# Converting the down-projection weight to bf16 during the gate/up stage, through a DRAM copy

**Profiler page.** The page is one execution under the profiler, slowest core; times in us unless marked ns, Lnnn a source line. Parts: engine busy times, 40 slices in busy tenths (PEclk is TensorE's granted clock), DMA queues, the critical chain, the costliest instruction groups (busy, mean ns, idle before and its releaser), DMA issues.

```text
span 3814.8 us, 34540 instructions; the slowest of 8 cores (3767.2 to 3814.8 us)
## 1 busy us (share of the span) xinstructions
PE 2833.4 (74%) x12377; PEld 1209.9 (32%) x12592; DVE 1392.6 (37%) x2087; ACT 603.7 (16%) x1102; POOL 288.1 (8%) x292
## 2 busy tenths in 40 slices
PE   2287879788888878657598988988886366636666
PEld 0041514242433425113244444434432122212222
DVE  4631313323141313110266767566665122212221
ACT  1113122222213131201011111111111000000000
POOL 0000000000000000011000101000011011101111
PEclk8698989898988989879799999999998677768777
DMA  4230211202020200061756565664652988868885
GB/s 140 78 104 5 68 39 35 71 2 71 4 69 5 68 5 24 22 231 56 182 133 154 129 157 130 146 149 117 149 136 52 235 216 209 211 179 214 210 209 135
DMA packets 630696, 433.42 MB, mean 114 GB/s; under 512 B 8576, under 2 KB 598400, under 8 KB 630144
## 3 DMA queue, kind: packets, MB, share of 16 engines
q1 hardware_dynamic: 612608, 376.65, 37.6%
q0 software_dynamic: 17920, 54.54, 4.9%
HBM read 393.41 MB, written 37.75 MB: 113 GB/s over the span
## 4 chain that ended last, share of the span: by engine, by line
PE 57%; DVE 19%; DMA 10%; issue 8%; SPq 4%; ACT 3%; DVEq 0%; another core or an unknown queue 0%; ACTq 0%; POOLq 0%
PE ps L796 13%; PE ps L699 12%; PE ps L348 7%; PE ps L402 6%; PE ps L449 4%; SPq L66 4%; DVE arena L783 4%; PE ps L466 3%; PE ps L437 3%; DVE arena L484 3%; PE ps L472 3%; DMA d_hT<-arena 2%; PE ps L543 2%; DMA arena<-wqT 2%; PE ps L487 2%
## 5 line engine op out<-in xcount | busy, mean ns | idle before, releaser
L699 PE MATMUL ps<-arena 128*128 128x512 bf16 x4005 | 931.3, 387 | 35.5 <-DVE arena L675 28.4
L796 PE MATMUL ps<-arena 128*128 128x512 bf16 x2007 | 525.1, 425 | 340.7 <-DVE arena L783 337.5
L699 PEld LDWEIGHTS ps<-arena 128*128 128x128 bf16 x4096 | 407.1, 101 | 506.5 <-issue 58.4
L796 PEld LDWEIGHTS ps<-arena 128*128 128x128 bf16 x2048 | 217.6, 107 | 647.9 <-issue 453.4
L348 PE MATMUL ps<-arena 128*128 128x512 bf16 x1504 | 354.0, 388 | 66.7 <-DVE arena L328 63.7
L484 DVE RECIPROCAL arena<-ps 1x512 f32<-1x512 f32 x32 | 107.1, 3345 | 761.3 <-PE ps L466 761.3
L453 ACT ACTIVATE arena<-ps 128x512 bf16<-128x512 f32 x384 | 229.3, 597 | 320.3 <-PE ps L449 310.9
L348 PEld LDWEIGHTS ps<-arena 128*128 128x128 bf16 x1536 | 151.3, 99 | 264.9 <-issue 92.3
L402 PE MATMUL ps<-arena 128*128 128x256 bf16 x2048 | 231.7, 274 | 0.0
L818 DVE TENSOR_TENSOR arena<-arena 128x512 f32<-128x512 f32 x32 | 22.2, 693 | 569.4 <-ACT arena L806 569.4
L402 PEld LDWEIGHTS ps<-arena 128*128 128x128 bf16 x2048 | 203.4, 99 | 27.7
(11 more groups left out here) (70 smaller groups left out, 1832.9 us busy)
## 6 DMA issues: line engine op xcount, KB each, us to landing
arena<-wgu SPq DMA_DIRECT2D x128, 1024.0 KB, 14.0
arena<-wd SPq DMA_DIRECT2D x64, 2048.0 KB, 20.9
arena<-xT SPq DMA_DIRECT2D x4, 4096.0 KB, 16.2
arena<-wkT SPq DMA_DIRECT2D x8, 2048.0 KB, 13.6
arena<-wvT SPq DMA_DIRECT2D x8, 2048.0 KB, 9.5
arena<-wqT SPq DMA_DIRECT2D x8, 2048.0 KB, 9.7
arena<-wpT SPq DMA_DIRECT2D x4, 4096.0 KB, 14.9
d_hT<-arena POOLq DMA_DIRECT2D x128, 128.0 KB, 3.1
```

The costliest lines, as they stand in the source:

```text
L699: tok = E("tensor", lambda e, f=f, tc=tc, bank=bank, gv=gv: e.matmul(ps[bank][:], xnv[:, f, tc * 128:(tc + 1) * 128], gv[:, f, :], start=( ...
L796: tok = E("tensor", lambda e, ic=ic, bank=bank, wdv=wdv: e.matmul(ps[bank][:], wdv[:, ic, :], hTv[:, ic, :], start=(ic == 0), stop=(ic == ...
```

**Starting point.**

| | us |
|---|---|
| median of 3 launches | 3917.87 (3835.99 to 3945.52) |
| profiled launch | 3816.32 |
| its span on the slowest core (core 6) | 3814.8 |
| spans of the 8 cores | 3767.2 to 3814.8 |
| PE busy | 2833.4 (74%) |
| VectorE busy | 1392.6 (37%) |
| ScalarE busy | 603.7 (16%) |
| GpSimd busy | 288.1 (8%) |
| moved by DMA | 433.42 MB, mean 114 GB/s |

**Reference program.**

```python
xn = _layernorm(x, axis=-1)
s = attn(xn, w_atten, w_proj)              # 16 heads, rope, causal
h = silu(xn @ w_gate) * (xn @ w_up)        # 2048 -> 8192
h = sparsify_2to4(h)                       # keep the 2 largest |h| of every 4
x = x + s * silu(h @ w_down)               # 8192 -> 2048
```

**Change tried.** The down weight is converted once, in the gate/up stage: each block `ip` loads one half of a group's `w_down` (2 MB f32, on GpSimd's queue) into one staging tile, VectorE casts it, and GpSimd's queue stores the bf16 copy to a DRAM buffer `d_wdb`. The down-projection loads its weight from `d_wdb` (1 MB a half, 8 KB in a row per partition) without a cast, in both sweeps. To make room, the gate/up staging goes from four tiles to two. The load of h is split in two halves of 4 MB, each waited for by its own matmuls.

```diff
-    gstag2 = [A.alloc(NF * 128) for _ in range(4)]
+    gstag2 = [A.alloc(NF * 128) for _ in range(2)]
+    wdp_st = [A.alloc(NIC * 64)]
+    wdp_bf = [A.alloc(NIC * 32, BF16)]
...
         for qt in range(4):
-            t_gl = kb.dma("sync", gstag2[qt][:].rearrange("p (c d) -> p c d", d=128),
-                          srcw, ["dG0", "dG1", "dG2", "dG3"][qt],
-                          [gstag_free.get(qt)] +
+            qs = (4 * ip + qt) % 2
+            t_gl = kb.dma("sync", gstag2[qs][:].rearrange("p (c d) -> p c d", d=128),
+                          srcw, ["dG0", "dG1"][qs],
+                          [gstag_free.get(qs)] +
...
-            gstag_free[qt] = t_gc
+            gstag_free[qs] = t_gc
...
+        fcw, hw_ = ip // 2, ip % 2
+        srcw = wd[hw_ * (I // 2):(hw_ + 1) * (I // 2),
+                  fcw * 128:(fcw + 1) * 128].rearrange("(c p) d -> p c d", p=128)
+        t_wpl = kb.dma("gpsimd", wdp_st[0][:].rearrange("p (c d) -> p c d", d=128),
+                       srcw, "dWQ0" if ip % 2 == 0 else "dWQ1",
+                       [wdp_cast.get(ip - 1)] +
+                       ([ph3_tail_ss, ph3_tail_act, ph3_tail_pe] if ip == 0 else []))
+        t_wpc = E("vector", lambda e: e.tensor_copy(wdp_bf[0][:], wdp_st[0][:]),
+                  [t_wpl, wdp_spill.get(ip - 1)], "DVE")
+        wdp_cast[ip] = t_wpc
+        t_wps = kb.dma("gpsimd",
+                       d_wdb[:, (2 * fcw + hw_) * NIC * 64:(2 * fcw + hw_ + 1) * NIC * 64],
+                       wdp_bf[0][:], "dWDS0" if ip % 2 == 0 else "dWDS1",
+                       [t_wpc])
+        wdp_spill[ip] = t_wps
         if ip + 2 < NIP:
             wgu_load(ip + 2)
...
-    wd_st2 = [A.alloc(NIC * 64) for _ in range(3)]
...
-        t_ht = kb.dma("sync", hTv,
+        t_ht1 = kb.dma("sync", hTv[:, 0:NIC // 2, :],
+                       d_hT[:].rearrange("p (c x) -> p c x", x=OWN)
+                       [:, 0:NIC // 2, sweep * 512:(sweep + 1) * 512],
+                       "dHTB", ph4a_tail + hT_read)
+        t_ht = kb.dma("sync", hTv[:, NIC // 2:NIC, :],
                       d_hT[:].rearrange("p (c x) -> p c x", x=OWN)
-                      [:, :, sweep * 512:(sweep + 1) * 512],
-                      "dHTB", ph4a_tail + hT_read)
+                      [:, NIC // 2:NIC, sweep * 512:(sweep + 1) * 512],
+                      "dHTB2" if sweep == 0 else "dHTB3", ph4a_tail)
...
                 for hf in range(2):
-                    srcw = wd[hf * (I // 2):(hf + 1) * (I // 2),
-                              fc * 128:(fc + 1) * 128].rearrange("(c p) d -> p c d", p=128)
-                    hfs = (2 * fc + hf) % 3
                     t_wl = kb.dma("sync",
-                                  wd_st2[hfs][:].rearrange("p (c d) -> p c d", d=128),
-                                  srcw, ["dWD0", "dWD1", "dWDB0"][hfs],
-                                  [wdst_free.get(hfs)] + (ph4a_tail if sweep == 0 and fc == 0 else []))
-                    t_c = E("vector", lambda e, par=par, hf=hf, hfs=hfs: e.tensor_copy(
-                        wd_b[par][:].rearrange("p (c d) -> p c d", d=128)
-                        [:, hf * (NIC // 2):(hf + 1) * (NIC // 2), :],
-                        wd_st2[hfs][:].rearrange("p (c d) -> p c d", d=128)),
-                        [t_wl, wd_read.get(fc - 2),
-                         ph4a_tail[2] if sweep == 0 and fc < 2 else None], "DVE")
-                    wdst_free[hfs] = t_c
-                    casts.append(t_c)
+                                  wd_b[par][:].rearrange("p (c d) -> p c d", d=128)
+                                  [:, hf * (NIC // 2):(hf + 1) * (NIC // 2), :]
+                                  .rearrange("p c d -> p (c d)"),
+                                  d_wdb[:, (2 * fc + hf) * NIC * 64:(2 * fc + hf + 1) * NIC * 64],
+                                  ["dWD0", "dWD1", "dWDB0", "dWDB1"][2 * (fc % 2) + hf],
+                                  [wd_read.get(fc - 2)] +
+                                  (ph4a_tail if sweep == 0 and fc == 0 else []))
+                    casts.append(t_wl)
...
-                    [t_wc, t_ht, gprev.get(bank)] +
+                    [casts[0], t_wc, t_ht1 if ic < NIC // 2 else t_ht,
+                     gprev.get(bank)] +
```

More of the change, by code:

```diff
@@ L169, in build_nc @@
               "dW0", "dW1", "dW2", "dY", "dYB", "dWP0", "dWP1",
-              "dG0", "dG1", "dG2", "dG3", "dS", "dHT0", "dHT1", "dHTB",
-              "dWD0", "dWD1", "dWDS0", "dWDS1", "dWDB0", "dWDB1",
+              "dG0", "dG1", "dG2", "dG3", "dS", "dHT0", "dHT1", "dHTB", "dHTB2", "dHTB3",
+              "dWD0", "dWD1", "dWQ0", "dWQ1", "dWDS0", "dWDS1", "dWDB0", "dWDB1",
               "dSI0", "dSI1", "dXI0", "dXI1", "dOUT0", "dOUT1",
@@ L598, in build_nc @@
     sp_jobs = []
+    wdp_cast = {}
+    wdp_spill = {}
     def emit_sparsify_chain(ipg2, tc, t_sq, t_hb, slot):
@@ L669, in wgu_load @@
                 .rearrange("(c p) d -> p c d", p=128)
-            t_gl = kb.dma("sync", gstag2[qt][:].rearrange("p (c d) -> p c d", d=128),
-                          srcw, ["dG0", "dG1", "dG2", "dG3"][qt],
-                          [gstag_free.get(qt)] +
+            qs = (4 * ip + qt) % 2
+            t_gl = kb.dma("sync", gstag2[qs][:].rearrange("p (c d) -> p c d", d=128),
+                          srcw, ["dG0", "dG1"][qs],
+                          [gstag_free.get(qs)] +
                           ([ph3_tail_pe, ph3_tail_act, ph3_tail_dve]
                            if ip == 0 and qt == 0 else []))
-            t_gc = E("vector", lambda e, ip=ip, qt=qt: e.tensor_copy(
+            t_gc = E("vector", lambda e, ip=ip, qt=qt, qs=qs: e.tensor_copy(
                 wgu_bf[ip % 2][:].rearrange("p (c d) -> p c d", d=512)
                 [:, :, qt * 128:(qt + 1) * 128],
-                gstag2[qt][:].rearrange("p (c d) -> p c d", d=128)),
+                gstag2[qs][:].rearrange("p (c d) -> p c d", d=128)),
                 [t_gl, gu_read.get(ip - 2) if qt == 0 else None,
@@ L742, in build_nc @@
         emit_transpose(*tp_jobs.pop(0))
-    ph4a_tail = [hT_spills[-1], hT_spills[-2], sp_prev,
+    ph4a_tail = [hT_spills[-1], hT_spills[-2], sp_prev, wdp_spill[30], wdp_spill[31],
                  sg_read.get(0), sg_read.get(1),
@@ L759, in build_nc @@
     wd_read = {}
-    wdst_free = {}
     out_toks = []
```

**After the run.** The kernel now needs 9.7% more time.

| | before | changed |
|---|---|---|
| median of ten launches, us | 3828.85 (3800.43 to 4127.01) | 4252.14 (4173.02 to 4471.78) |
| ratio of undisturbed launches | 1 | 1.0974 (95%: 1.0906 to 1.1042) |
| gate/up stage, us | 1154.8 | 1799.3 |
| down-projection, us | 815.6 | 500.2 |

The change made the kernel 9.7% slower. Several launches of both kernels had one die at a lower clock; the ratio leaves these out, so it is not the quotient of the medians, and since one die was disturbed in the changed kernel's profiled launch too, its rows are those of core 6, on the other die (span 4158.0 us).

The account below looks back on a forecast made before the run. VectorE's in-order waits for loads were to bound the gate/up stage, PE the down-projection: 3918 + 415 - 300, about 4030 us, put at 4000 since some loads may land earlier; range 3800 to 4180 us.

Parts of the forecast that it names:

- 32 groups give back about 270 us: Down-projection: without casts and with half the bytes, PE sets the pace, a group of 64 matmuls taking 14.7 us, not 23.2.
- the h waits: Down-projection: two waits for h of some 60 to 70 us lose perhaps 15 us each; about 300 us gained with the groups.
- Two new waits: Gate/up stage: VectorE waits for the down weight (17 us, odd blocks) and the late quarters; 42 us a pair with casts.
- Each block waits for a 1 MB load ... of which I put 10: Gate/up stage: two staging tiles delay the third and fourth quarter's requests; load lands in 14.0 us, 10 waited each block.
- TensorE's lead: Gate/up stage: PE can run up to six banks ahead, hiding perhaps 16 us and leaving 26 us more a pair.
- The strongest way to the other side: Gate/up stage: loads land in about 10 us, a pair loses 10, 160 in all; near 3780 us; over 2% faster: 0.22.
- The base: Whole kernel before the change: the sum started from 3918 us.

**Why the prediction was wrong.**

**The main cause.** The kernel became slower because the conversion was put into a stage whose VectorE takes its instructions in order, with loads that land late in front of its casts. The gate/up stage grew from 1154.8 to 1799.3 us, and the down-projection gave back only 315.4. The growth divides, by kernels that carry one more piece each (each read from one trace):

| gate/up stage | us | step |
|---|---|---|
| before | 1154.8 | |
| two staging tiles for the gate/up weights in place of four, nothing else | 1314.2 | +159 |
| and the cast and store of the down weight, its load left out after block 0 | 1417.3 | +103 |
| and its 2 MB load: the changed kernel | 1799.3 | +382 |

The first and last rows come from another round than the middle two, in which the kernel before was some 60 us slower. So 159 may be too much by as much (launches of the same round differ by 126 us), and 382 too little.

The largest piece is the 2 MB load a block. Taking it out of the changed kernel brought the traced core's span from 4158.0 to 3809.0 us. It acts twice. VectorE waits for it (252.4 us, after odd blocks only, since there the request stands behind the h stores). And it delays the gate/up weights' own loads: VectorE's wait for these, by four quarters of 1 MB a block, was 422 us without it and 543 with it. The trace shows where: on average 22.5 us after an odd block, where the next down weight is requested beside the third quarter, and 11.0 after an even one, where it is not; without the load it was 12.4 and 13.1, and with the request made right after each block's cast 23.1 and 22.2. Mending the order of the requests went only part of the way: with four tiles again the stage took 1560.9 us, with the down weight requested earlier 1725.6, with both 1451.6, and with both and without the load 1236.1. The added 6 MB for every two blocks (two loads of 2 MB, two stores of 1 MB) keep the DMA engines busy in a stretch: in the kernel with both they were 0.78 to 0.95 busy for over 50 us around the end of an even block, and TensorE still stopped for 21.40 us at the next block's first transpose.

The Trainium skill's page "DMA: Bandwidth & Descriptors" ("Issuing engines are not separate DMA queues") says that transfers issued from different engines run on the same 16 DMA engines and interleave. The runs agree: the down weight on GpSimd's queue did not stay out of the way of the sync engine's loads, as the 22.5 us beside it and the 11.0 without it show.

**"32 groups give back about 270 us", with the h waits about 300: right.** The prediction let TensorE set the pace of the down-projection's 32 groups of 64 matmuls, and put the waits for h at the start of its two sweeps 15 us shorter each. The stage gave 315.4 us. The groups went from 23.2 to 14.1 us (14.7 had been put), which is (23.2 - 14.1) x 32 = 291 us. TensorE's idle time at the second sweep's start fell from 57.6 to 33.7 us, and that is the other 24. At the first it fell from 62.5 to 44.0 us, but this lies in the gate/up stage as measured here, where the last block's wait for the down weight, 17.3 us ahead of the last transposes, took it back.

**Two new waits, in odd blocks for the down weight, in each block for the quarters: right in kind.** In one stretch of the trace VectorE waits, after an odd block, 15.13 us for the down weight and then 14.76 and 6.69 us for the third and the fourth quarter, and after the even block 8.69 and 3.37 us for these two alone. The down weight's wait, put at 17 us a pair of blocks, measured 252.4/16 = 15.8.

**"Each block waits for a 1 MB load ... of which I put 10": the step that failed.** With two staging tiles the third and fourth quarter of a block's weights are requested only when the first two have been cast, and the prediction put 10 us of waiting a block, 20 a pair. They were waited for 543/16 = 33.9 us a pair (3 of these the kernel before had too). The rest of the sum held: 15.8 + 33.9 + 4.6 for two casts is 54 us, and the loss was 644.5/16 = 40.3 us a pair, so TensorE's lead hid some 11 to 14 (16 had been put). The prediction had 26 for this loss; of the missing 14 us a pair, 11 to 14, or 175 to 220 us in all, are this one term. 10 us a block was a fair size for two tiles with the old traffic: with the staging alone cut to two tiles VectorE waited 370.1/32 = 11.6 us a block, and in the changed kernel 11.0 after even blocks. It was wrong after odd blocks, 22.5 us, where the down weight's load goes out at the same time. The landing times of the kernel before were used for a kernel with another load on the DMA engines.

**The strongest way to the other side, loads that land in about 10 us under TensorE's lead (3780 us): did not happen.** The quarters' loads did have a median of 10.7 us, but VectorE waited for two of the four, requested just before the wait, and after odd blocks these came later. TensorE's lead covered only a part: in the stretch told above it stopped for 28.83 us.

**The rival that was missing.** That the added load would slow the loads already there was in no term. With four tiles and the earlier request, where neither queueing fault is left, the stage took 1451.6 us with the load and 1236.1 without it, and the quarters' median from issue to landing was 20.8 and 13.9 us.

**The base.** The sum started from 3918 us, the median of three launches; ten gave a median of 3829. The forecast growth was 82 us (4000 - 3918), the two spans differ by 343. The high base brought the forecast nearer to the measured time by luck.

**What to carry to other kernels.**

Work moved into another stage brings its transfers along: size the waits in the receiving stage with the new bytes on the DMA engines, in the stretch in which they fall, not by the landing times or the mean DMA share from before (0.56 and 0.58 over 200 us in the two kernels, 0.94 while all engines stood still). On an engine that takes instructions in order, a cast that waits for a load holds up everything behind it, here the PSUM reads that let TensorE go on, so a load wants to be requested a full period ahead, its staging tile not be taken from another load, and its request not fall together with one that is waited for. When a conversion costs tiles, transfers and casts, find its price for each before counting the gain: here some 159, 382 and 103 us against 315.

**What the runs showed of the hardware.**

VectorE's casts and GpSimd's DMA issues lengthen each other. In the changed kernel the 2.42 us cast at 2615.10 us (others of the same shape take 1.23) ran while GpSimd issued the down weight's load; the profile of GpSimd's issues there:

```profile
2614.06 0.70 POOL L66 DMA_DIRECT2D d_wdb<-arena  x1 [14.93 <-DVE arena L749]
2614.76 1.71 POOL L66 DMA_DIRECT2D arena<-wd  x1
```

With four tiles and the early request it is seen the other way as well. GpSimd's issues, then VectorE, in that kernel:

```profile
2400.60 0.75 POOL L66 DMA_DIRECT2D d_hT<-arena  x1 [3.84 <-DVE arena L733]
2404.65 1.89 POOL L66 DMA_DIRECT2D d_hT<-arena  x1 [3.30 <-DVE arena L656]
...
2407.68 2.53 POOL L66 DMA_DIRECT2D arena<-wd  x1
```

```profile
2403.95 2.29 DVE L763 CAST arena<-arena 128x4096 bf16<-128x4096 f32 x1
2406.16 6.41 DVE L685 CAST arena<-arena 128x2048 bf16<-128x2048 f32 x4
```

The store's issue took 1.89 us under the 2.29 us cast, 0.75 without one, and four casts, with the 2.53 us issue of a load beside them, took 6.41 us, where the kernel before has 5.22. The Trainium skill's page "SBUF — State Buffer" ("Who interferes with whom") says that the two engines share a port pair as an exclusive lock and that the order of issue decides who is blocked; both directions here agree. It is a side cost: the 128 casts took 179.0 us in that kernel, 157.1 in the kernel before.

For the same rate the DMA engines were less busy with the bf16 copy (8 KB in a row) than with the f32 weight (512 B in a row): the down-projection moved 203 GB/s at a DMA share of 0.58, and the kernel before 211 GB/s at 0.82. That the rows' length makes the difference is likely but not shown, since no run changes it alone. At the start of the down-projection, with the bf16 weight and h in flight together, 344 GB/s were reached at 0.98; in the burst of the changed gate/up stage a share of 0.94 moved 250 GB/s.
